# Indirect DMAs of GpSimd given out in other counts per turn, in a block of expert layers and linear attention

**Profile.** The page is one execution under the profiler, slowest core; times in us unless marked ns, Lnnn a source line. Parts: engine busy times, 40 slices in busy tenths (PEclk is TensorE's granted clock), DMA queues, the critical chain, the costliest instruction groups (busy, mean ns, idle before and its releaser), DMA issues.

```text
span 390.3 us, 8183 instructions
## 1 busy us (share of the span) xinstructions
PE 309.6 (79%) x2281; PEld 278.1 (71%) x2281; DVE 221.3 (57%) x808; ACT 147.8 (38%) x435; POOL 241.7 (62%) x237
## 2 busy tenths in 40 slices
PE   2553999998967899997852888999887799998960
PEld 2443999998766788876741776888676699798850
DVE  6680684222183888886595559898838722431213
ACT  2452484544414323223560332323246554343420
POOL 3207577777786787782436377777755377777750
PEclk9999999999969999999995899999999999999995
DMA  8626678776572322233037432322233676976615
GB/s 212 130 107 186 192 241 257 224 223 196 160 238 86 103 65 89 66 95 96 18 126 244 146 97 60 93 66 89 86 118 108 211 231 206 303 203 202 204 51 168
DMA packets 44201, 58.52 MB, mean 150 GB/s; under 512 B 6776, under 2 KB 38016, under 8 KB 44160
## 3 DMA queue, kind: packets, MB, share of 16 engines
q1 hardware_dynamic: 37120, 41.75, 36.7%
q0 software_dynamic: 5888, 12.07, 9.8%
q10 hardware_dynamic: 1152, 4.19, 2.9%
HBM read 46.58 MB, written 11.40 MB: 149 GB/s over the span
## 4 chain that ended last, share of the span: by engine, by line
PE 35%; POOL 23%; DVE 13%; DMA 12%; issue 8%; ACT 7%; SPq 0%; ACTq 0%; POOLq 0%; DVEq 0%
PE bank L577 14%; POOL kv L471 8%; POOL xs L440 8%; PE bank L605 8%; DMA xs<-rows_scr,row_from 6%; POOL y_scr L448 6%; PE bank L637 5%; PE bank L522 2%; PE bank L589 2%; ACT rows L754 2%; DMA y_scr<-y_sb,row_i 2%; DVE at_lane L1003 2%; DMA back<-y_scr 2%; DVE xn L900 2%; DVE hid L1029 1%
## 5 line engine op out<-in xcount | busy, mean ns | idle before, releaser
L577 PE MATMUL bank<-xs_t,w_up 128*128 128x128 f32 x1104 | 148.7, 285 | 9.8 <-DVE hid L1029 6.0
L577 PEld LDWEIGHTS bank<-xs_t,w_up 128*128 128x128 f32 x1104 | 138.0, 199 | 18.0 <-DVE hid L1029 7.3
L448 POOL DMA_INDIRECT y_scr<-y_sb,row_i x92 | 91.5, 995 | 50.8 <-ACT y_sb L780 33.0
L440 POOL DMA_INDIRECT xs<-rows_scr,row_from x92 | 90.2, 980 | 50.8 <-issue 22.3
L1029 DVE TENSOR_TENSOR hid<-silu,bank 128x384 f32<-128x384 f32 x92 | 50.6, 550 | 93.9 <-PE bank L577 91.8
L605 PE MATMUL bank<-w_sb,hid 128*128 x552 | 79.2, 280 | 3.9 <-DVE own L1104 1.8
L605 PEld LDWEIGHTS bank<-w_sb,hid 128*128 128x128 f32 x552 | 69.4, 193 | 6.4 <-issue 5.1
L768 ACT ACTIVATE silu<-bank 128x384 f32<-128x384 f32 x92 | 45.2, 491 | 58.9 <-PE bank L577 56.3
L776 ACT ACTIVATE xs_t<-bank 128x128 f32<-128x128 f32 x92 | 25.4, 276 | 50.7 <-PE bank L589 50.7
L637 PE MATMUL bank<-kv,consts_sb 128*128 128x288 f32 x128 | 38.0, 419 | 6.3 <-POOL kv L471 5.7
L589 PE MATMUL bank<-consts_sb,xs 128*128 128x128 f32 x92 | 27.0, 294 | 18.9 <-DMA xs<-rows_scr,row_from 18.7
(11 more groups left out here) (103 smaller groups left out, 297.6 us busy)
## 6 DMA issues: line engine op xcount, KB each, us to landing
w_up<-in_L_ffn_w_dram SPq DMA_DIRECT2D x184, 176.0 KB
rows_scr<-rows ACTq DMA_DIRECT2D x8, 512.0 KB, 4.1
back<-y_scr SPq DMA_DIRECT2D x16, 256.0 KB, 4.3
xs<-rows_scr,row_from POOLq DMA_INDIRECT x92, 3.5
y_scr<-y_sb,row_i POOLq DMA_INDIRECT x92
x_sb<-in_L_attn_x_dram SPq DMA_DIRECT2D x4, 256.0 KB, 4.3
w_sb<-in_L_ffn_w_dram SPq DMA_DIRECT2D x2, 512.0 KB, 7.2
out_dram<-x_sb SPq DMA_DIRECT2D x8, 128.0 KB, 2.4
```

What stands on the lines that cost most here:

```text
L440: g.indirect_dma_start(xs[:, n % RING, :], None, rows_scr[b], bass.IndirectOffsetOnAxis(ap=row_from[:, b, j:j + 1], axis=0)).then_inc(xs_i ...
L448: g.indirect_dma_start(y_scr[b], bass.IndirectOffsetOnAxis(ap=row_i[:, b, j:j + 1], axis=0), y_sb[:, b, j, :], None).then_inc(y_out[b], 16)
L577: ins = pe.matmul(up_bank[:, c * P:(c + 1) * P], w_up[:, n % W_RING, w, c * P:(c + 1) * P], xs_t[:, n % XT_RING, :], start=True, stop=True)
```

**Old kernel.**

| | before |
|---|---|
| median of 3 runs | 392.69 us (391.2 to 396.78) |
| the profiled execution, its span | 392.09 us, 390.3 us |
| PE (TensorE) busy | 309.6 us, 79% |
| DVE (VectorE) busy | 221.3 us, 57% |
| ACT (ScalarE) busy | 147.8 us, 38% |
| POOL (GpSimd) busy | 241.7 us, 62% |
| scatters, L448 | x92, mean 995 ns |
| gathers, L440 | x92, mean 980 ns |

**Computes.**

```python
def ffn(x):                                   # x: 2048 tokens x 128
    scores = softmax(x @ gate_w.T)            # 8 experts
    _, sel = top_k(scores + expert_bias, 2)
    order = argsort(sel.reshape(-1), stable=True)
    token = order // 2
    routed = x[token] * top_scores[order][:, None]
    for e in range(8):                        # m: the rows of expert e
        xe = routed * m
        out += (silu(xe @ w1[e]) * (xe @ w3[e])) @ w2[e] * m    # hidden 352
    return zeros.at[token].add(out)

def attn(x):                                  # 16 heads of 8
    Q, K = relu(rope(x @ wq)), relu(rope(x @ wk));  v = x @ wv
    kv = cumsum(einsum('blhd,blhm->blhdm', K, v), axis=1)
    num = einsum('blhd,blhdm->blhm', Q, kv)
    den = einsum('blhd,blhd->blh', Q, cumsum(K, axis=1))[..., None]
    return (num / (den + 1e-6)).reshape(b, l, 128) @ wo

x = x + 0.5 * ffn(layernorm(x))
x = x + attn(layernorm(x))
x = x + 0.5 * ffn(layernorm(x))
```

**Change tried.**

`RING` is the number of gathered tiles held in SBUF. The number of tiles gathered and scattered by each turn comes from two functions. `BACK` counts turns from the end of batch 0 to its first combine. The second half of batch 1's first normalisation and its gate logits move behind batch 0's routing. Half of the last read back is issued by ScalarE.

```diff
-RING = 8
+RING = 24
 LEAD = 6
-BACK = 5
+BACK = 4
...
+    def tiles_fetched(r, i):
+        if r == 0 and i >= NT - 3:
+            return max(NT + 3, min(NT + 4 + 2 * (i - NT - 1), i + LEAD + 1)) if i > NT else NT + 3
+        if r == 1:
+            return min(i + LEAD + 1 + max(0, i) // 2, RUN)
+        return min(i + LEAD + 1, RUN)
+
+    def products_spread(r, i):
+        if r == 0 and 2 <= i < NT - 2:
+            return 2 * (i - 1) // 3
+        if r == 0 and NT - 2 <= i <= NT:
+            return (2 * (NT - 4)) // 3 + 3 * (i - NT + 3)
+        return i - 1 if i < RUN else RUN
+
+    def spread(upto):
+        nonlocal spread_to
+        while spread_to < upto:
+            order.append(("spread", spread_to))
+            spread_to += 1
...
             order.append(("down", r, i))
-            fetch(min(r * RUN + i + LEAD + 1, (r + 1) * RUN))
+            spread(r * RUN + products_spread(r, i))
+            fetch(r * RUN + tiles_fetched(r, i))
...
-    order += [("normalise", 1, 0), ("normalise", 1, 1)]
+    order += [("normalise", 1, 0)]
     for step in range(CHOOSE_B, PLACE_E + 1):
         route(0, step)
-        if step == PLACE_A:
-            order += [("logits", 1, 0), ("logits", 1, 1)]
+    order += [("normalise", 1, 1), ("logits", 1, 0), ("logits", 1, 1)]
     route(1, CHOOSE_A)
...
-        beside[NT + 1 + BACK + g, 1] = [lambda g=g: order.append(("combine", BATCH, g))]
+        beside[NT + 6 + g, 1] = [lambda g=g: order.append(("combine", BATCH, g))]
...
-                for i in range(GROUPS):
+                for i in range(GROUPS if s < BATCH + 1 else GROUPS // 2):
...
-            at = [(s + 1) * NT + 4 + W_RING for s in range(BATCH)]
+            at = [(s + 1) * NT + BACK - 1 + W_RING for s in range(BATCH)]
...
-            def turn(r, i):
-                if i >= 2:
-                    spread_y(r * RUN + i - 2)
-                if i == RUN:
-                    spread_y(r * RUN + RUN - 1)
...
-                elif what == "down":
-                    turn(*args)
+                elif what == "spread":
+                    spread_y(*args)
...
-                pe.wait_ge(xn_ok[b], norm * TB + (h + 1) * HALF)
...
+                    pe.wait_ge(xn_ok[b], norm * TB + h * HALF + t + 1)
...
+            act.wait_ge(y_out[1], 16 * NT * 2)
+            for i in range(GROUPS // 2, GROUPS):
+                act.dma_start(back[:, 1, i * TG:(i + 1) * TG].rearrange("p t k d -> p (t k d)"),
+                              y_tok[1][:, i * TG * TW:(i + 1) * TG * TW]).then_inc(y_back[1][i], 16)
```

More of the change, by code:

```diff
@@ L99 @@
 AHEAD = 1
-BACK = 5
+BACK = 4
 def plan():
     order = []
-    fetched, routed = 0, 0
+    fetched, routed, spread_to = 0, 0, 0
     def fetch(upto):
```

**Estimate beforehand.** GpSimd's in-order list was taken to bound expert turns without attention: two indirect DMAs, 2.57 us, against 2.12 us of TensorE. 392.7 - 5 + 12 + 3 + 8 - 0.5 = 410, taken as 407 us; range 394 to 416.

**Effect.** The edit cost 6.7% of the run time.

The changed kernel took 418.68 us (median of 4 runs, 416.8 to 421.0) against 394.74 us (4 runs) of the kernel before on the same chip: 1.067 times as long, 95% interval 1.062 to 1.073. The profiled execution took 419.49 us; its span is 417.7 us, 27.4 us more than the 390.3 us of before.

A forecast was written before the change was run, and what follows sets the result against it.

The forecast's parts named there:

- the gains of the first round: First round: sooner routing at the start and sooner attention of batch 0, together 5 us gained.
- the sooner routing at the start: Start: half of batch 1's normalisation leaves the path of batch 0's routing, about 2 us gained.
- 3 us for attention: Batch 0: 5 gathers fewer (6.4 us) ahead of its last scatter, less TensorE held in turns 24 to 28; some 3 us sooner.
- The early gathers between the rounds: End of first round: six gathers ahead of the scatters of tiles 44 and 45; 12 us later, less 5 gained, net 7.
- the weight loads behind the read back hold TensorE: Between the rounds: the next round's weight loads, which release TensorE at 213.45 us, stand behind batch 1's delayed reload.
- 3 us for batch 1's attention: Second round: three extra gathers stand ahead of key-value products in batch 1's attention, 3 us lost.
- 8 us behind the last routing: After the last routing: 24 operations instead of 13 ahead of a scatter; 12 us, about 4 given back, 8 us lost.
- The divided last read back: End of the kernel: the shared last reload saves 0.5 us.
- The step from 410 to 407 us: Final sum: 410 us lowered to 407, as stalls may overlap.

**Why the prediction was right about the direction and wrong about the size.**

The prediction was 407 us, 394 to 416; the kernel took 418.68 us. Slower was right; the time lies above the range. The terms added up to 17 us more than before, and between the two traces it was 27.4 us. Most of the difference lies in the first round.

**The main cause.** GpSimd works through its list in order, and in the second round the change put gathers, which nothing needed yet, ahead of the scatters that a combine waits for. The last scatter of batch 2 went out 30.5 us after the first gather that follows the last routing, instead of 16.6 us, and SyncE and VectorE passed the wait on to TensorE, which had no up product for 14.67 us. With the counts of gathers in the second round alone put back the kernel took 402.4 us, 16.3 us less than the changed kernel; with all counts put back 390.71 us. That the wait costs, and not the gathers as such, showed when only the read back and combine of batch 2 were put eight turns later in their engines' lists: 406.46 us, and the pause was gone.

**Where the prediction failed: the gains of the first round, "together 5 us".** It set 2 us for the sooner routing at the start. It set 3 us for attention, since five gathers fewer (6.4 us) stood ahead of the last scatter of batch 0, reduced for the gathers held back. The first part held (first gather 1.65 us sooner). The second had the wrong sign: attention's first rotary sum, its first step on GpSimd, came 2.8 us later than before, at 124.72 us, though that scatter went out 7.6 us sooner. The step counted operations in GpSimd's list and missed that they form a ring with TensorE: the gather waits behind a scatter, the scatter for a product, the product stands behind the transpose of the tile being gathered, 6.7 us a pass. With the holding back of gathers alone removed, attention started at 117.28 us, 4.6 us sooner than before the change, and the kernel took 411.46 us. Nor was the scatter's place worth 3 us without that ring: with all counts put back attention started at 117.61 us, as soon within 0.4 us. In the changed kernel the read back waited on SyncE behind weight loads until 101.67 us, 9.7 us after the scatter was issued, and the combine on VectorE behind a gated product until 108.03 us.

**The early gathers between the rounds, set at 12 us less the 5 gained: net 7; the restart came 13.1 us later** (TensorE's first up product of the second round, from 213.45 to 226.58 us). The distance was counted well: the last scatter was set 8.4 us after the first of the six gathers and came 8.9 us after it. But that gather, counted on 5 us sooner than before, came 2.2 us later (208.82 against 206.63), so what missed is again the gain of the first round. With these six gathers alone put back behind the scatters the kernel took 413.06 us, 5.6 us less, and the read back came 6.8 us sooner. The rest of the delay does not come from them: the scatter stood at 203.39 us before, and the last product itself is now ready only at about 210.7 us. Attention one turn sooner has a part in that: with all counts put back it began 4.3 us sooner than before, and the read back still came 0.9 us later than before, since the last two down products of the round now stand behind the whole routing in the list. That gain had been counted and is given back. The sooner attention was not put back alone.

**That the weight loads behind the read back hold TensorE** between the rounds was right but is only half of the wait. With the first weights of the next round put ahead of the read back the kernel took 416.77 us: the up product came at 213.09 us and the next one waited 8.96 us for VectorE, which had the combines ahead of its gated product.

**The terms of the second round, 3 us for batch 1's attention and 8 us behind the last routing**, came out as 4.15 and 8.60 us between the two traces. In attention three extra gathers ahead of key-value products were counted; the trace has four, some 1.3 us each (issued at 244.08, 254.88, 269.07 and 283.44 us). The last scatter of batch 2 was expected 30.7 us after the first of the gathers (340.7 - 310.0) and came after 30.5. Taken back alone the counts give more, 4.9 and 10.9 us. The difference of 2.3 us in the tail is close to what the kernel with all counts put back gains there over the kernel before (66.2 us against 68.0 from that gather to the last product); whether the ring of 24 tiles gives it was not tried alone.

**The divided last read back, set at 0.5 us gained**, gained nothing: from its issue to the first sum it took 3.37 us with two queues and 2.89 us with one, and from its issue to the end of the span 9.3 us against 8.5 us.

**The step from 410 to 407 us**, "as stalls may overlap", had no run behind it, and the runs show no such overlap: the three parts of the counts, put back one at a time, give back 29.1 us, and together 28.0 us.

**What to carry to other kernels.**

When one queue does two kinds of work, ask of each kind what waits for it and when; an operation issued before anything needs it delays everything behind it, even if the total stays the same. Follow such a delay through every in-order queue that it meets, and look for rings: two engines that each stand behind the other's next piece lose a full round trip a turn, which a count of operations doesn't show. A start made sooner is worth only what the next wait leaves of it, so price it at that wait.

**What the runs showed of the hardware.**

Where GpSimd waited for nothing else, most of its indirect DMAs went out 1.25 to 1.34 us apart (mostly 0.94 to 1.04 us each and 0.30 us between) whatever their order, gathers or scatters, nine gathers in a row included.

A long wait of TensorE is paid twice. After the 14.67 us without an up product the granted clock read 0.50 from 360 to 370 us, and the first up product took 2.90 us instead of 1.50. The Trainium skill ("TensorE: Matmul & The Clock Gate", "What's actually happening") says that "the default state is throttled, and activity releases the throttle"; the windows after this wait agree, with 0.91 from 370 to 380 us, once the products ran again.
